# The order of the score tiles, the weighing and the projections within a step of an attention layer

## The chip, the cores and the metric

The kernel runs on one core of a Trainium2 chip. The metric is the time of one execution on the device in microseconds (us). Three runs of the kernel before took 1749.62 to 1753.74 us, with a median of 1753.68 us.

## The reference, cut to what matters

The program computes two transformer layers on x of 8 batches x 256 channels x 512 positions. Each layer is a cross attention on a context of the same shape and then a feed-forward part (64 routed experts in the first layer, a small routed network in the second). The change touches the two attentions only. One of them is, cut down:

```python
q = Wq @ layernorm(x[b]) + bq      # 256 x 512; 16 heads of 16 channels
k = Wk @ ctx[b] + bk               # layer 0 also rotates q and k
v = Wv @ ctx[b] + bv
scores = q[head].T @ k[head] * 0.25            # 512 x 512 for each of 16 heads
p = softmax(scores, axis=-1)
x[b] = x[b] + Wo @ (p @ v[head].T, all heads) + bo
```

## The kernel before, in words

`attention` (L225) is written out engine by engine: each engine runs its own list of instructions, and semaphores order the lists against each other. The kernel works on four heads at a time (a quad), and on 128 of 512 positions at a time; one such piece is a **step**. A quad has MT = 4 steps, a batch has 4 quads and so 16 steps, and the 8 batches have 128 steps in each layer. The position of a step in its quad is `at`, from 0 to 3.

The scores are made twice. `plain_scores` makes a tile of scores (128 queries x 512 keys, buffer `sc`) only to find each row's maximum; VectorE takes it (`maximum`, L835). This is done LEAD = 8 steps ahead. `turn_max` (L594) turns a quad's maxima from columns into rows by a product with the identity, once per quad, in the step with `at` 0; ScalarE copies the result out (`max_rows`, L744) and SyncE stores it beside the queries, so that it becomes one more row of them. `shifted_scores` makes the scores again, transposed and with the maximum already subtracted (buffer `st`); ScalarE takes their exponential (L774) into `probs`. `weigh` (L622) multiplies the values by these and sums over the four steps of a quad in `o_ps`. A column of ones in the values gives the denominators.

In each step TensorE makes four shifted tiles (two calls, `pair` 0 and 1, of two tiles each), four plain tiles (the same), one `weigh` of four products for the step before, and **half a projection unit**. A unit is a 128 x 512 tile of the queries, keys, values or the output projection of some batch (table UNITS, L552, L561, L572), summed in the bank `misc`; each quad has two, `one` and `two`, each made in two halves. Where a unit's batch doesn't exist, `keep_warm` makes a product of no use in its place (L633). ScalarE takes q, k and v units out of `misc` (`unit_out`, L728 and L737), VectorE takes output units out (L922). In layer 0 VectorE also shuffles the channels of each q and k unit (`shuffle_unit`, L827) for the rotation, as soon as ScalarE has taken it out.

**Rings.** `st` and `sc` have BANKS = 3 banks each, for four tiles in each step. So a shifted tile waits until the exponential of the shifted tile three before it is done (`exp_set`), and a plain tile until the maximum of the one three before it is done (`ring_free` on `max_set`). The fourth tile of a step thus waits on the first of the same step. The turned maxima take one place in the ring of `sc`, between the second and the third plain tile of a step with `at` 0, so that there the third plain tile waits on the first and the fourth on the second.

Two tiles of a call stand in different rows of the array (partitions 0 and 64, `at = ROWS * e`).

On the other engines the order of a step is fixed as well. ScalarE: the four exponentials, then (at 0) the copy of `o_ps` (L783, it waits for `weigh`) and `max_rows`, or (at 1 and 3) `unit_out`. VectorE: the four maxima, then (at 1 and 3) the shuffle or the output unit. The projection unit's first half waits until the unit before it is out of `misc` (`evacuated`).

Of the kernel before, what the change touches and what calls it, by code (L numbers as in the profile page):

```python
# [224 lines left out]
def attention(nc, tag, dram, X, mem, scale, rows, collected, norm, following, start_on_pool=None):  # L225
# [7 lines left out]
    with ExitStack() as ctx:  # L233
# [88 lines left out]
        def unit_of(b, quad, second):  # L322

            name, ahead = UNITS[quad][second]
            return (name, b + ahead) if 0 <= b + ahead < B else None
# [30 lines left out]
        def evacuated(name, b):  # L356

            if name == "bo":
                return bo_set, 1
            if name[0] == "v":  # L360
                return vz_set, 2 * b + int(name[1]) + 1
            if name[0] == "o":
                return x_set, 2 * b + int(name[1]) + 1
            return qf_set, number(name, b) + 1
# [166 lines left out]
        def _(pe):  # L531
# [45 lines left out]
            def plain_scores(gs, pair):  # L577

                b, quad, nt = gs // STEPS, gs // MT % QUADS, gs % MT
                p, i = b % 2, 2 * quad + pair  # L580
                if nt == 0 and pair == 0 and quad % 2 == 0:
                    for stack in stacks_in.values():
                        pe.wait_ge(stack, STACK_DMAS * (2 * b + quad // 2 + 1))
                for e in range(2):
                    at = ROWS * e
                    ring_free(pe, sc_use[gs, 2 * pair + e])
                    pe.matmul(sc[:, sc_use[gs, 2 * pair + e] % BANKS, :],  # L587
                              qst[p][at:at + SCORE_K, i, 128 * nt:128 * (nt + 1)],
                              kst[p][at:at + SCORE_K, i, :], start=True, stop=True).then_inc(sc_made, 1)

            def turn_max(q):
                pe.wait_ge(max_set, 16 * (q + 1))
                ring_free(pe, t_use[q])
                pe.matmul(sc[0:16, t_use[q] % BANKS, 0:128], mx[q % 2][:], ident[:], start=True, stop=True)\  # L594
                  .then_inc(t_made, 1)

            def shifted_scores(g, pair):

                b, quad, mt = g // STEPS, g // MT % QUADS, g % MT
                p, i, n = b % 2, 2 * quad + pair, QUAD * g + 2 * pair  # L600
                if mt == 0 and pair == 0:
                    q = g // MT
                    pe.wait_ge(mrow_in[q % 2], 32 * (q // 2 + 1))
                for e in range(2):
                    at = ROWS * e
                    if n + e >= BANKS:
                        pe.wait_ge(exp_set, n + e - BANKS + 1)
                    pe.matmul(st[:, (n + e) % BANKS, :], kst[p][at:at + SHIFT_K, i, 128 * mt:128 * (mt + 1)],  # L608
                              qst[p][at:at + SHIFT_K, i, :], start=True, stop=True).then_inc(st_made, 1)

            def weigh(g):

                b, quad, mt = g // STEPS, g // MT % QUADS, g % MT
                q = g // MT
                pe.wait_ge(exp_set, QUAD * g + 4)
                if mt == 0:
                    if quad == 0:
                        pe.wait_ge(vz_set, 2 * (b + 1))
                    if q > 0:
                        pe.wait_ge(u_set, q)  # L620
                for j in range(QUAD):
                    mm = pe.matmul(o_ps[32 * j:32 * (j + 1), :], vz[b % 2][:, mt, QUAD * quad + j, :],  # L622
                                   probs[g % PROBS][:, j, :], start=(mt == 0), stop=(mt == MT - 1))
                mm.then_inc(pv_done, 1)
# [5 lines left out]
            def keep_warm(bank, times, columns):  # L630

                for _ in range(times):
                    pe.matmul(bank[:, 0:columns], wk[:, 0, 0:128],  # L633
                              wk[:].rearrange("p c o -> p (c o)")[:, 0:columns], start=True, stop=True)
# [35 lines left out]
            def unit_half(unit, c):  # L670
                nonlocal last_unit
                if unit is None:
                    pe.wait_ge(*evacuated(*last_unit))
                    keep_warm(misc, 1, C)
                    return
                if c == 0:
                    pe.wait_ge(*evacuated(*last_unit))
                product(*unit, misc, c)
                last_unit = unit

            def step(g):
                b, quad, at, q = g // STEPS, g // MT % QUADS, g % MT, g // MT
                gs = g + LEAD
                one, two = unit_of(b, quad, 0), unit_of(b, quad, 1)
                shifted_scores(g, 0)
                if gs < B * STEPS:
                    plain_scores(gs, 0)
                if at == 0:
                    if g > 0:
                        weigh(g - 1)  # L690
                elif at == 1:
                    unit_half(one, 1)
                else:
                    unit_half(two, at - 2)
                if at == 0 and q + 1 < QUADS * B:
                    turn_max(q + 1)
                shifted_scores(g, 1)
                if gs < B * STEPS:
                    plain_scores(gs, 1)
                if at == 0:  # L700
                    unit_half(one, 0)
                else:
                    weigh(g - 1)

            for g in range(B * STEPS):
                step(g)
# [1170 lines left out]
```

## Time and profile before

| | |
|---|---|
| median of 3 runs | 1753.68 us |
| profiled execution, its own time | 1754.07 us |
| its span in the trace | 1752.1 us |
| TensorE busy | 1667.3 us, 95% of the span |
| VectorE busy | 1097.0 us, 63% |
| ScalarE busy | 857.1 us, 49% |
| attention of layer 0, steady part | from 92 to 478 us |
| attention of layer 1, steady part | from 1160 to 1560 us |

A row of a timeline has the start in us from the span's start, the length in us, the engine, the line in the kernel, the operation, what it writes and reads, how many instructions are merged in the row, and in brackets how long the engine had been idle before it and for whom it waited. PE is TensorE's matmul, PEld its loading of weights, DVE is VectorE, ACT ScalarE, SPq the queue of SyncE. A pair of tiles is one row with x2. The products of `weigh` and of the units appear as two records each. The names carry a0 for the attention of layer 0 and a1 for that of layer 1.

### The profile page before, as it was taken

The page shows a single profiled execution, that of the slowest core. Times are in us where ns is not written, and L with a number is a line of the kernel's source. Part 1 is how long each engine was busy: PE and PEld are TensorE (multiplying, and loading weights), DVE is VectorE, ACT ScalarE, POOL GpSimd, SP SyncE. Part 2 cuts the span into 40 slices and gives each one's busy share as a digit, 9 for nine tenths or more (in the row PEclk, how much of TensorE's full clock was granted, in tenths as well). Part 3 has the DMA queues.
Part 4 walks back from the last instruction along what each step waited for, and adds up shares of the span by engine and source line. Part 5 has one row for each costly group of instructions (what it writes and reads, how often), then busy time and mean ns, then how long its engine had stood idle before and what let it go on. Part 6 is the DMA issues. An engine that isn't in the chain of part 4 may idle for free. (4 is left out here: it accounts for less than half of the span.)

```text
span 1752.1 us, 28217 instructions
## 1 busy us (share of the span) xinstructions
PE 1667.3 (95%) x9208; PEld 887.1 (51%) x9208; DVE 1097.0 (63%) x2380; ACT 857.1 (49%) x1650; POOL 745.3 (43%) x669
## 2 busy tenths in 40 slices
PE   9899999999998998799999977899999999998998
PEld 6333333333337886688888853333333333336664
DVE  5987888788875777122222248587888787873221
ACT  1377766776662433122222210477666666663443
POOL 5847565756000776211111137767666733000000
PEclk9899999999999999899999989799999999998999
DMA  7454555455208100599999858888887855204000
GB/s 199 78 95 102 113 113 97 92 112 101 54 22 297 34 25 19 187 341 354 347 351 351 311 167 163 145 142 159 160 161 142 156 107 102 57 20 157 0 0 12
DMA packets 121216, 247.30 MB, mean 141 GB/s; under 512 B 24466, under 2 KB 25874, under 8 KB 120724
## 3 DMA queue, kind: packets, MB, share of 16 engines
q1 hardware_dynamic: 90804, 186.21, 40.5%
q0 software_dynamic: 20480, 42.04, 11.6%
q10 hardware_dynamic: 9824, 17.70, 2.8%
q8 instruction: 57, 0.93, 0.3%
q14 instruction: 51, 0.42, 0.1%
HBM read 153.05 MB, written 40.47 MB: 110 GB/s over the span
## 5 line engine op out<-in xcount | busy, mean ns | idle before, releaser
L835 DVE TENSOR_REDUCE a1mx<-a1sc 128x1 f32<-128x512 f32 x512 | 331.6, 683 | 93.8 <-PE a1sc L587 92.7
L835 DVE TENSOR_REDUCE a0mx<-a0sc 128x1 f32<-128x512 f32 x512 | 328.0, 683 | 80.5 <-PE a0sc L587 80.3
L774 ACT ACTIVATE a0probs<-a0st 128x512 f32<-128x512 f32 x512 | 277.6, 594 | 149.6 <-PE a0st L608 147.3
L774 ACT ACTIVATE a1probs<-a1st 128x512 f32<-128x512 f32 x512 | 277.6, 594 | 149.3 <-PE a1st L608 146.4
L1311 PEld LDWEIGHTS m0wide<-m0gxT,m0w 128*128 128x128 f32 x1536 | 183.6, 194 | 31.8 <-issue 31.8
L1311 PE MATMUL m0wide<-m0gxT,m0w 128*128 128x128 f32 x1536 | 184.1, 277 | 1.7 <-ACT m0gxT L1365 1.7
L1536 POOL DMA_INDIRECT m0gx<-token_rows,m0tokens x64 | 60.9, 952 | 237.2 <-PE m0tp L1290 226.2
L622 PE MATMUL a0o_ps<-a0probs,a0vz 128*32 128x512 f32 x1024 | 138.1, 612 | 0.2 <-ACT a0probs L774 0.2
L608 PE MATMUL a1st<-a1qst,a1kst 49*128 49x512 f32 x512 | 130.8, 504 | 7.6 <-DMA a1qst<-a1mrow 7.6
L622 PE MATMUL a1o_ps<-a1probs,a1vz 128*32 128x512 f32 x1024 | 137.5, 609 | 0.2 <-ACT a1probs L774 0.2
L608 PEld LDWEIGHTS a1st<-a1qst,a1kst 49*128 49x128 f32 x512 | 48.8, 185 | 175.3 <-ACT a1probs L774 129.5
L608 PEld LDWEIGHTS a0st<-a0qst,a0kst 49*128 49x128 f32 x512 | 48.8, 185 | 170.9 <-ACT a0probs L774 131.2
L608 PE MATMUL a0st<-a0qst,a0kst 49*128 49x512 f32 x512 | 130.5, 503 | 3.8 <-DMA a0qst<-a0mrow 3.8
L1372 ACT ACTIVATE m0sg<-m0wide 128x128 f32<-128x128 f32 x64 | 17.8, 278 | 237.4 <-PE m0wide L1311 237.4
L132 POOL DMA_INDIRECT X<-expert_rows,index x72 | 113.4, 1574 | 46.1 <-DMA X<-expert_rows,index 25.1
L1491 DVE TENSOR_TENSOR m0hx<-m0wide,m0sg 128x128 f32<-128x128 f32 x64 | 18.7, 292 | 171.7 <-ACT m0sg L1373 171.7
L587 PE MATMUL a1sc<-a1kst,a1qst 48*128 48x512 f32 x512 | 121.4, 426 | 5.0 <-DVE a1mx L835 3.6
L1526 POOL DMA_INDIRECT table<-m0choices,index x96 | 94.5, 984 | 71.1 <-issue 63.2
L587 PE MATMUL a0sc<-a0kst,a0qst 48*128 48x512 f32 x512 | 120.8, 420 | 3.6 <-DVE a0mx L835 1.4
L1483 DVE TENSOR_SCALAR m0eo<-m0down,m0tokens 128x512 f32<-128x512 f32 x64 | 48.0, 751 | 74.1 <-PE m0down L1300 71.0
L1002 POOL TENSOR_TENSOR a0shuf<-a0shuf,a0sin_t 128x512 f32<-128x512 f32 x30 | 38.5, 1282 | 113.9 <-DVE a0shuf L827 113.9
L587 PEld LDWEIGHTS a1sc<-a1kst,a1qst 48*128 48x128 f32 x512 | 61.1, 189 | 27.1 <-DVE a1mx L835 12.2
(274 smaller groups left out, 2703.3 us busy)
## 6 DMA issues: line engine op xcount, KB each, us to landing
m0w<-in_gate_up SPq DMA_DIRECT2D x64, 768.0 KB, 6.2
m0w<-in_down SPq DMA_DIRECT2D x64, 256.0 KB, 6.8
expert_rows<-m0eo ACTq DMA_DIRECT2D x64, 256.0 KB, 7.2
a0kst<-a0halves SPq DMA_DIRECT2D x96, 128.0 KB, 4.2
a1kst<-a1halves SPq DMA_DIRECT2D x96, 128.0 KB
a0qst<-a0halves SPq DMA_DIRECT2D x93, 128.0 KB, 4.5
a1qst<-a1halves SPq DMA_DIRECT2D x93, 128.0 KB, 5.8
m0w<-in_down SPq DMA_DIRECT2D x64, 128.0 KB, 8.3
```

Of the source, the lines that this page charges most:

```text
L132: pool.indirect_dma_start(out=self.X[:, CT * b + t, :], out_offset=None, in_=self.mem["expert_rows"], in_offset=self.offset(CT * b + t, k) ...
L587: pe.matmul(sc[:, sc_use[gs, 2 * pair + e] % BANKS, :], qst[p][at:at + SCORE_K, i, 128 * nt:128 * (nt + 1)], kst[p][at:at + SCORE_K, i, :] ...
L608: pe.matmul(st[:, (n + e) % BANKS, :], kst[p][at:at + SHIFT_K, i, 128 * mt:128 * (mt + 1)], qst[p][at:at + SHIFT_K, i, :], start=True, sto ...
L622: mm = pe.matmul(o_ps[32 * j:32 * (j + 1), :], vz[b % 2][:, mt, QUAD * quad + j, :], probs[g % PROBS][:, j, :], start=(mt == 0), stop=(mt ...
L774: nc.scalar.activation(probs[g % PROBS][:, 2 * pair + e, :], st[:, n % BANKS, :], ACT.Exp, scale=scale).then_inc(exp_set, 1)
L835: dve.tensor_reduce(mx[q % 2][:, col:col + 1], sc[:, sc_use[gs, j] % BANKS, :], AX.X, ALU.max, negate=True).then_inc(max_set, 1)
L1002: pool.tensor_tensor(sh, sh, sin_t[:], ALU.mult).then_inc(pool_chain, 1)
L1311: mm = pe.matmul(wide[p][:, 128 * m:128 * (m + 1)], w1[r][:, k, 128 * m:128 * (m + 1)], gxT[p][:, k, :], start=(k == 0), stop=(k == KT - 1))
L1483: dve.tensor_scalar(eo[p][:], down[p][:], weight_of, None, ALU.mult).then_inc(eo_set, 1)
L1491: dve.tensor_tensor(hx[p][:, 0, :], wide[p][:, 128:256], sg[:, 0, :], ALU.mult)
L1526: pool.indirect_dma_start(out=table, out_offset=bass.IndirectOffsetOnAxis(index[:, t, k:k + 1].bitcast(U32), 0), in_=choices[:, t, k, :], ...
L1536: pool.indirect_dma_start(out=gx[e % GATHERED][:], out_offset=None, in_=token_rows, in_offset=bass.IndirectOffsetOnAxis(tokens[:, e, 0:1]. ...
```

## The change

Within a step TensorE's list is written in another order; nothing is added or removed. Before, the two calls of score tiles are apart: after the first pair of shifted and of plain tiles comes half a unit (with `at` 0: the weighing), and after the second pair the weighing (with `at` 0: half a unit). Now both pairs of shifted and of plain tiles come in one sequence, with the turn still between them where `at` is 0; then the weighing, then half a unit. The other engines' lists are as they were.

```diff
--- before.py
+++ after.py
@@ -685,22 +685,15 @@
                 shifted_scores(g, 0)
                 if gs < B * STEPS:
                     plain_scores(gs, 0)
-                if at == 0:
-                    if g > 0:
-                        weigh(g - 1)
-                elif at == 1:
-                    unit_half(one, 1)
-                else:
-                    unit_half(two, at - 2)
                 if at == 0 and q + 1 < QUADS * B:
                     turn_max(q + 1)
                 shifted_scores(g, 1)
                 if gs < B * STEPS:
                     plain_scores(gs, 1)
-                if at == 0:
-                    unit_half(one, 0)
-                else:
+
+                if g > 0:
                     weigh(g - 1)
+                unit_half((one, two)[at // 2], at % 2)
 
             for g in range(B * STEPS):
                 step(g)
```

**A step with the turn (at 0), TensorE, layer 0.** a0st are shifted tiles, a0sc plain tiles (and the turned maxima, from ident), a0o_ps the weighing, a0misc the unit. Before:

```order
L608 MATMUL a0st<-a0qst0,a0kst0 128x512 x2
L587 MATMUL a0sc<-a0kst1,a0qst1 128x512 x2
L622 MATMUL a0o_ps<-a0probs1,a0vz0 32x512 x4
L594 MATMUL a0sc<-ident,a0mx1 16x128
L608 MATMUL a0st<-a0qst0,a0kst0 128x512 x2
L587 MATMUL a0sc<-a0kst1,a0qst1 128x512 x2
L552 MATMUL a0misc<-a0context0,a0wk 128x512
```

Now:

```order
L608 MATMUL a0st<-a0qst0,a0kst0 128x512 x2
L587 MATMUL a0sc<-a0kst1,a0qst1 128x512 x2
L594 MATMUL a0sc<-ident,a0mx1 16x128
L608 MATMUL a0st<-a0qst0,a0kst0 128x512 x2
L587 MATMUL a0sc<-a0kst1,a0qst1 128x512 x2
L622 MATMUL a0o_ps<-a0probs1,a0vz0 32x512 x4
L552 MATMUL a0misc<-a0context0,a0wk 128x512
```

The four products of the weighing have moved from ahead of the turn to behind the second pair of plain tiles; the half unit was and is at the end.

**The step behind it (at 1), TensorE.** Before:

```order
L608 MATMUL a0st<-a0qst0,a0kst0 128x512 x2
L587 MATMUL a0sc<-a0kst1,a0qst1 128x512 x2
L552 MATMUL a0misc<-a0context0,a0wk 128x512
L608 MATMUL a0st<-a0qst0,a0kst0 128x512 x2
L587 MATMUL a0sc<-a0kst1,a0qst1 128x512 x2
L622 MATMUL a0o_ps<-a0probs2,a0vz0 32x512 x4
```

Now:

```order
L608 MATMUL a0st<-a0qst0,a0kst0 128x512 x2
L587 MATMUL a0sc<-a0kst1,a0qst1 128x512 x2
L608 MATMUL a0st<-a0qst0,a0kst0 128x512 x2
L587 MATMUL a0sc<-a0kst1,a0qst1 128x512 x2
L622 MATMUL a0o_ps<-a0probs2,a0vz0 32x512 x4
L552 MATMUL a0misc<-a0context0,a0wk 128x512
```

The half unit has moved from between the pairs to behind the weighing. With `at` 2 and 3 it is the same.

**The last eight steps of a layer, which have no plain tiles, TensorE, end of layer 0.** Before:

```order
L608 MATMUL a0st<-a0qst1,a0kst1 128x512 x2
L622 MATMUL a0o_ps<-a0probs2,a0vz1 32x512 x4
L608 MATMUL a0st<-a0qst1,a0kst1 128x512 x2
L572 MATMUL a0misc<-a0att,a0wo 128x512
L608 MATMUL a0st<-a0qst1,a0kst1 128x512 x2
L622 MATMUL a0o_ps<-a0probs0,a0vz1 32x512 x4
L622 MATMUL a0o_ps<-a0probs1,a0vz1 32x512 x4
```

Now:

```order
L608 MATMUL a0st<-a0qst1,a0kst1 128x512 x4
L622 MATMUL a0o_ps<-a0probs2,a0vz1 32x512 x4
L572 MATMUL a0misc<-a0att,a0wo 128x512
L608 MATMUL a0st<-a0qst1,a0kst1 128x512 x4
L622 MATMUL a0o_ps<-a0probs0,a0vz1 32x512 x4
L572 MATMUL a0misc<-a0att,a0wo 128x512
L622 MATMUL a0o_ps<-a0probs1,a0vz1 32x512 x4
```

Four shifted tiles stand in one run, where half a unit stood between two and two.

## Rows read from the trace of the kernel before

**Rows 1.** The page of the profiled execution: section 1, all engines.

```profile
PE 1667.3 (95%) x9208; PEld 887.1 (51%) x9208; DVE 1097.0 (63%) x2380; ACT 857.1 (49%) x1650; POOL 745.3 (43%) x669
```

**Rows 2.** Stretches: us, PE, PEld, DVE, ACT, POOL busy, granted clock, DMA, GB/s.

```profile
56.00:64.00 8.00, 7.00 (x18) 2.57 (x18) 6.95 (x13) 3.38 (x7) 7.44 (x7) 0.65 0.16 42
92.00:478.00 386.00, 381.90 (x2064) 139.24 (x2062) 311.31 (x533) 272.30 (x527) 221.38 (x192) 1.00 0.48 97
```

**Rows 3.** Timeline, TensorE, one step and the next one's start: start, length, instruction.

```profile
258.24 0.50 PE L608 MATMUL a0st<-a0qst,a0kst 49*128 49x512 f32 x2
258.58 0.39 PE L587 MATMUL a0sc<-a0kst,a0qst 48*128 48x512 f32 x2
258.90 1.06 PE L622 MATMUL a0o_ps<-a0probs,a0vz 128*32 128x512 f32 x8
259.90 0.50 PE L608 MATMUL a0st<-a0qst,a0kst 49*128 49x512 f32 x2
260.55 1.13 PE L561 MATMUL a0misc<-a0wv,a0context 128*128 128x256 f32 x4
261.62 0.50 PE L608 MATMUL a0st<-a0qst,a0kst 49*128 49x512 f32 x2
```

**Rows 4.** Timeline, ScalarE and VectorE in the same step.

```profile
258.78 1.08 ACT L774 ACTIVATE a0probs<-a0st 128x512 f32<-128x512 f32 x2 [0.64 <-PE a0st L608]
259.00 1.29 DVE L835 TENSOR_REDUCE a0mx<-a0sc 128x1 f32<-128x512 f32 x2 [0.43 <-PE a0sc L587]
```

**Rows 5.** Timeline, TensorE, a step that turns the maxima.

```profile
267.35 1.06 PE L622 MATMUL a0o_ps<-a0probs,a0vz 128*32 128x512 f32 x8
268.23 0.38 PE L594 MATMUL a0sc<-ident,a0mx 128*16 128x128 f32 x2
268.54 0.50 PE L608 MATMUL a0st<-a0qst,a0kst 49*128 49x512 f32 x2
```

**Rows 6.** Timeline, last steps of layer 0: a ring wait on the exponential.

```profile
496.36 2.01 ACT L774 ACTIVATE a0probs<-a0st 128x512 f32<-128x512 f32 x4
496.47 1.02 PE L608 MATMUL a0st<-a0qst,a0kst 49*128 49x512 f32 x2
496.99 0.18 PEld L608 LDWEIGHTS a0st<-a0qst,a0kst 49*128 49x128 f32 x1 [0.34 <-ACT a0probs L774]
497.42 1.06 PE L622 MATMUL a0o_ps<-a0probs,a0vz 128*32 128x512 f32 x8
...
500.02 1.06 PE L622 MATMUL a0o_ps<-a0probs,a0vz 128*32 128x512 f32 x8
```

**Rows 7.** Timeline, layer 0: a projection, its shuffle and a wait on a maximum.

```profile
252.18 0.69 ACT L728 ACTIVATE a0qf<-a0misc,a0biases 128x512 f32<-128x512 f32 x1
253.05 0.75 DVE L827 STREAM_SHUFFLE a0shuf<-a0qf 128x512 f32<-128x512 f32 x1
253.69 2.56 DVE L835 TENSOR_REDUCE a0mx<-a0sc 128x1 f32<-128x512 f32 x4
255.02 0.18 PEld L587 LDWEIGHTS a0sc<-a0kst,a0qst 48*128 48x128 f32 x1 [0.41 <-DVE a0mx L835]
```

**Rows 8.** Timeline, TensorE, beginning of layer 0: idle time, and then longer instructions.

```profile
59.02 0.79 PE L587 MATMUL a0sc<-a0kst,a0qst 48*128 48x512 f32 x1 [0.70 <-DVE a0mx L835]
...
66.05 1.93 PE L622 MATMUL a0o_ps<-a0probs,a0vz 128*32 128x512 f32 x8
```

**Rows 9.** Timeline, TensorE: turns: a batch of layer 0; a batch of layer 1, its last quad's.

```profile
196.48 0.38 PE L594 MATMUL a0sc<-ident,a0mx 128*16 128x128 f32 x2
...
253.87 0.38 PE L594 MATMUL a0sc<-ident,a0mx 128*16 128x128 f32 x2
...
1258.69 0.38 PE L594 MATMUL a1sc<-ident,a1mx 128*16 128x128 f32 x2
...
1303.26 0.38 PE L594 MATMUL a1sc<-ident,a1mx 128*16 128x128 f32 x2
...
1317.32 0.38 PE L594 MATMUL a1sc<-ident,a1mx 128*16 128x128 f32 x2
```

## The prediction, made before the changed kernel ran

> **What bounds the kernel now.** I read the page's section 1 first. TensorE is busy for 95% of the span, VectorE for 63% and ScalarE for 49% [rows 1]. A mean over stages proves little, so I next took the steady part of layer 0's attention as a stretch: of 386 us TensorE is busy for 381.90, VectorE for 311.31 and ScalarE for 272.30, at a granted clock of 1.00 (the 2.4 GHz level) [rows 2]. There TensorE sets the pace and hardly ever stands still; VectorE, at 81%, is not far behind. A change of order in TensorE's list can only matter through what it makes TensorE wait for, or through what one instruction costs behind another.
>
> The timeline shows both. A step takes 261.62 - 258.24 = 3.38 us: a pair of shifted tiles 0.34, a pair of plain tiles 0.32, the weighing 1.00 (to the next pair of tiles at 259.90), both pairs again 0.65, half a unit 1.07 [rows 3]. The other two engines work in two bursts per step. ScalarE starts 0.54 us after the first shifted pair starts and needs 1.08 for two exponentials; VectorE starts 0.42 after the plain pair starts and needs 1.29 for two maxima [rows 3, 4]. Between one pair of a kind and the next lie 259.90 - 258.24 = 1.66 us, and both engines fit their two tiles into that. So the three banks of each ring are enough, with little to spare. The reader is to see here that the long work (weighing, unit) between the pairs is the time in which the rings are emptied.
>
> **The change, part by part.** No instruction is added or removed, and no DMA is moved. Moved are the half unit (at 1 to 3) and the weighing (at 0) to behind the second pairs. I take time zero at a step's first shifted pair and follow it.
>
> *Plain step.* Without waits, the second shifted pair would start at 0.66 and the weighing at 0.34 + 0.32 + 0.65 = 1.31. But the fourth shifted tile waits on the first one's exponential. That one starts at 0.54. From an exponential's start to the weight load that it released the trace has 496.99 - 496.36 = 0.63, and from that load of a single tile to the next product 497.42 - 496.99 = 0.43 [rows 6]. So the load comes at 0.54 + 0.63 = 1.17 and what is behind it at 1.60. The fourth plain tile waits on the first one's maximum. Two maxima take 1.29 and four 2.56, so 0.635 each further one [rows 4, 7]; from the start of the first maximum to the load released by the second are 255.02 - 253.69 = 1.33 [rows 7], so for one it is 0.70. It starts at 0.34 + 0.42 = 0.76, and its load comes at 1.46 at the earliest. The shifted ring thus rules: last pair at 1.60, weighing at 1.60 + 0.33 = 1.93. The lower bound is 1.46 + 0.43 = 1.89, the upper one (both waits behind each other) 1.60 + 0.43 = 2.03.
>
> Something is won back. A weighing followed by the turn takes 268.23 - 267.35 = 0.88 instead of 1.00 followed by score tiles [rows 3, 5]. Now the half unit follows, which is a product of full height as the turn is. I take 0.88; the other bound is 1.00. Step: 1.93 + 0.88 + 1.07 = 3.88, against 3.38.
>
> *Step with the turn.* The turned maxima take a ring place, so the fourth plain tile waits on the second maximum: its load comes at 0.76 + 1.33 = 2.09, the weighing at 2.52, the step takes 4.47. The turn's own 0.31 [rows 5] lies inside the wait.
>
> *Step behind a unit's end (at 2 and 0).* The unit now ends with the step, and is taken out at the beginning of the next: ScalarE from about 0.10 to 0.79 (0.69 long [rows 7]; the start is an estimate from a unit's 1.13 us length against its 1.07 us share of the step [rows 3] and ScalarE's reaction of 0.04 behind a pair that is 0.50 long). This delays the first exponential to about 0.70 for q and k units: the load comes at 1.33, the last pair at 1.76, the weighing at 2.09, and the step takes 4.04. In layer 0 it is worse: VectorE has the shuffle next in its list, ahead of the maxima. It starts 253.05 - (252.18 + 0.69) = 0.18 after ScalarE's end, and its next maximum 0.64 after that [rows 7], so at 0.79 + 0.18 + 0.64 = 1.61 and not 0.76. The fourth plain tile's load comes at 2.31, the weighing at 2.74, the step takes 4.69; with the turn (load at 1.61 + 1.33 = 2.94) 5.32. Value units (a shorter copy) and output units (VectorE free again at about 0.76) I cost at nothing; their cover is the 0.76 itself, and if it is missed a step is 0.1 longer, in 4 of 16 steps.
>
> *Sum.* A quad of plain steps takes 3 x 3.88 + 4.47 = 16.11; with q and k units in layer 0 2 x 3.88 + 4.69 + 5.32 = 17.77, in layer 1 2 x 3.88 + 4.04 + 4.47 = 16.27. A batch has two of either. Layer 0: 67.8 against 253.87 - 196.48 = 57.4 [rows 9], so +10.4. Layer 1: 64.8 against 1317.32 - 1258.69 = 58.6. That one holds some 58.6 - 4 x 14.06 = 2.4 above four quads like its last (1303.26 to 1317.32 [rows 9]), which I put down to VectorE's extra work in its beginning; kept, the batch grows by 8.6 us, swallowed by 6.2; I take 7.3. Five batches in each layer are complete: 52 + 36 = 88. The other three have ten quads with plain tiles per layer. In layer 0 three of them carry q and k units, at 10.4/2 - 1.9 = 3.3 each, the rest 1.9: 23; layer 1: ten at 7.3/4 = 1.8: 18. The last eight steps have no plain tiles: the weighing comes at 1.60, where 500.02 - 497.42 = 2.60 us went to a whole step [rows 6] in which the ring already held one pair for 0.95 instead of 0.34; I estimate +0.5 each, bounds 0.2 and 0.9, so 8 for 16 steps. Sum: 88 + 23 + 18 + 8 = 137 us. The profiled execution took 1754.07 us for a span of 1752.1, and the median of the runs is 1753.68, so the two can be used alike. 1754 + 137 = 1891 us.
>
> *Hidden.* The copy of o_ps now begins about 3.5 us into the step with the turn, and the turned maxima are copied behind it, near 4.3. The next step's first plain tile needs their bank at 4.47 + 0.34 = 4.8: just in time. Their store is wanted three steps later. No step of POOL or SyncE is late, since the steps they count by have become longer.
>
> The Trainium skill ("TensorE: Matmul & The Clock Gate", Part 2, on loading weights) says that weight loads may be pulled ahead of running products but that products stay in program order. By that rule nothing behind a waiting tile, the weighing included, can fill the hole; the trace agrees, since the weighing at 497.42 stands behind the waiting tile [rows 6] although its own inputs were long ready.
>
> **The rivals.**
>
> *The clock falls.* At the beginning of layer 0 TensorE waits 0.70 us for a maximum after other short waits, and the next products are longer: a weighing record of 1.93 us against 1.06 [rows 8, 3]. The stretch around it has a mean granted clock of 0.65, so it was partly at the 1.2 GHz level [rows 2]. The changed kernel has a hole of 0.6 us in every step, and of 1.4 in those behind a shuffle. Against it: each step also has 1.95 us of dense work, and the hole is no longer than in steps which kept the clock elsewhere. If one step in each shuffled quad half (26 in layer 0) runs at half clock, it takes 0.87 + 1.07 + about 0.5 = 2.4 us more: 26 x 2.4 = 62, so 1953 us.
>
> The Trainium skill has a rule for this (the same page, "A second HAM failure mode: psum-queue depth-cycling"): short idle times between groups of products, made by cycling through PSUM banks, can make the clock swing. By that rule the rival would be the likelier outcome; no row here shows holes of this pattern in steady state.
>
> *Not slower.* One change of kind between score tiles and full products goes in three of four steps, which is worth the 0.12 above. If both waits were covered, because the engines answer a burst faster than a lone pair, the step would be 3.26: 180 x 0.12 = 22 us less, 1732 us. It decides if the first exponential releases the fourth tile by 0.66 rather than 1.17. Against it stands every exponential of the trace [rows 4, 6].
>
> **How the numbers follow.** The forecast has 0.80, the fallen clock 0.14, not slower 0.06. The forecast's bounds: 0.15 us less in 240 steps gives 1855; the weighing at 1.00 adds 22 and layer 1's 2.4 us kept adds 7, so 1920. The range reaches towards the clock's case: 1852 to 1948. What one measurement here can tell from no change is about 0.3%: faster by more 0.04, within it 0.02, slower 0.94.
>
> **What would show it.** Right: shifted tiles waiting for ScalarE and plain ones for VectorE at the head of TensorE's waits, some 0.5 us per step; steps of 3.9, turns 4.5, and 4.7 and 5.3 behind a shuffle; the weighing at 0.88; clock 1.00. Wrong: a mean step near 3.4, a stretch in steady state with a granted clock under 0.95, or a total outside the range.

## The result

| | before | changed |
|---|---|---|
| median of the runs (4 each) | 1753.71 us (1749.62 to 1754.16) | 1953.06 us (1949.78 to 1965.26) |
| profiled execution | 1754.07 us | 1949.78 us |
| its mean granted clock of TensorE | 0.973 | 0.955 |

The changed kernel is slower: ratio 1.1155, 95% interval 1.1103 to 1.1208. The forecast was 1891 us with a range of 1852 to 1948. The direction is right; the loss is 199 us where 137 were forecast, and the time lies outside the range.

The page of the changed kernel, its span and section 1:

```profile
span 1947.9 us, 28217 instructions
PE 1805.9 (93%) x9208; PEld 939.0 (48%) x9208; DVE 1089.5 (56%) x2380; ACT 840.7 (43%) x1650; POOL 745.0 (38%) x669
```

Against [rows 1] TensorE has the same 9208 products, and yet is busy for 139 us more. That isn't more work: the end of a product's record is modelled, so part of the waiting shows as length, and products at the lower level of the clock, as shown below, are longer. The busy share fell by two points only, and from it alone a reader would not find the 196 us between the two spans. The steady stretches and the distances between starts tell more.

TensorE's waits for the two rings (engine, line, for whom: us in total, times, longest):

```profile
PE a0st L608 <- ACT a0probs L767: 23.8, 92, 0.5
PE a1st L608 <- ACT a1probs L767: 23.7, 92, 0.5
PE a0sc L587 <- DVE a0mx L828: 14.2, 29, 0.8
PE a1sc L587 <- DVE a1mx L828: 7.1, 12, 1.2
```

In the same view of the kernel before, no wait of a shifted tile for an exponential is listed (in the last steps of [rows 6] one shows at the weight load alone); now those waits are at the head of the list, 92 in each layer, with waits for maxima beside them. The four sum to 69 us only, since just the part in which no record runs is counted.

A plain step of layer 0 (the row's columns as ahead of the prediction):

```profile
246.84 0.50 PE L608 MATMUL a0st<-a0qst,a0kst 49*128 49x512 f32 x2
247.37 2.06 ACT L767 ACTIVATE a0probs<-a0st 128x512 f32<-128x512 f32 x4 [0.72 <-PE a0st L608]
247.61 2.48 DVE L828 TENSOR_REDUCE a0mx<-a0sc 128x1 f32<-128x512 f32 x4 [2.01 <-PE a0sc L587]
248.02 0.18 PEld L608 LDWEIGHTS a0st<-a0qst,a0kst 49*128 49x128 f32 x1 [0.65 <-ACT a0probs L767]
248.78 1.06 PE L622 MATMUL a0o_ps<-a0probs,a0vz 128*32 128x512 f32 x8
249.78 1.12 PE L552 MATMUL a0misc<-a0context,a0wk 128*128 128x512 f32 x2
250.83 0.50 PE L608 MATMUL a0st<-a0qst,a0kst 49*128 49x512 f32 x2
```

This is the forecast step, almost to the figure. ScalarE starts 0.53 us after the first pair and VectorE 0.77; the load of the fourth shifted tile comes at 248.02 - 246.84 = 1.18 (forecast 1.17), the weighing at 1.94 (forecast 1.93). But the weighing then takes 249.78 - 248.78 = 1.00 and not 0.88, and the step 250.83 - 246.84 = 3.99 instead of 3.88; before it was 3.38 [rows 3].

The step with the turn ahead of it:

```profile
242.19 0.50 PE L608 MATMUL a0st<-a0qst,a0kst 49*128 49x512 f32 x2
243.03 2.57 DVE L828 TENSOR_REDUCE a0mx<-a0sc 128x1 f32<-128x512 f32 x4 [1.58 <-PE a0sc L587]
244.79 1.07 PE L622 MATMUL a0o_ps<-a0probs,a0vz 128*32 128x512 f32 x8
245.78 1.13 PE L552 MATMUL a0misc<-a0context,a0wk 128*128 128x512 f32 x2
246.84 0.50 PE L608 MATMUL a0st<-a0qst,a0kst 49*128 49x512 f32 x2
```

The weighing comes at 244.79 - 242.19 = 2.60 (forecast 2.52), takes 0.99 again, and the step 4.65 (forecast 4.47). VectorE starts its first maximum at 243.03 - 242.19 = 0.84, and not at the 0.76 of a plain step, and the 0.08 is passed on to the weighing. In nearly all turn steps of both layers that aren't behind a shuffle it starts at 0.83 to 0.85.

The step behind it, in which the take-out and the shuffle of a key unit stand in the way:

```profile
250.94 0.69 ACT L721 ACTIVATE a0qf<-a0misc,a0biases 128x512 f32<-128x512 f32 x1 [1.50 <-PE a0misc L552]
251.81 0.73 DVE L820 STREAM_SHUFFLE a0shuf<-a0qf 128x512 f32<-128x512 f32 x1
252.17 0.50 PE L608 MATMUL a0st<-a0qst,a0kst 49*128 49x512 f32 x1 [0.38 <-ACT a0probs L767]
252.43 2.46 DVE L828 TENSOR_REDUCE a0mx<-a0sc 128x1 f32<-128x512 f32 x4
253.16 0.50 PE L587 MATMUL a0sc<-a0kst,a0qst 48*128 48x512 f32 x1 [0.48 <-DVE a0mx L828]
253.59 1.62 PE L622 MATMUL a0o_ps<-a0probs,a0vz 128*32 128x512 f32 x8
255.13 2.07 PE L552 MATMUL a0misc<-a0xn,a0wq 128*128 128x512 f32 x2
257.14 0.59 PE L608 MATMUL a0st<-a0qst,a0kst 49*128 49x512 f32 x2
```

ScalarE takes the unit out from 0.11 to 0.80 of the step, the shuffle starts at 0.98 and the first maximum at 1.60 (forecast 0.79, 0.97, 1.61). The fourth plain tile comes at 2.33 and the weighing at 2.76 (forecast 2.31 and 2.74). Then comes what the forecast held unlikely: the weighing takes 1.54 instead of 1.00 and the unit 2.01 instead of 1.05, and with the next pair the old length begins to come back. The granted clock was at 0.50 between 254 and 257 us, its lower level (1.2 GHz). In [rows 8] the same sign stood behind idle times at the beginning of layer 0.

Stretches of the changed kernel: us, then busy us of PE, PEld, DVE, ACT and POOL, the granted clock, share and rate of DMA. Both attentions without their beginnings, then a piece of layer 1, and last, for comparison, layer 1's steady part in the kernel before:

```profile
92.00:600.00 508.00, 473.33 (x2140) 172.48 (x2140) 319.15 (x558) 274.15 (x545) 221.67 (x192) 0.94 0.38 74
1240.00:1740.00 500.00, 470.14 (x2223) 175.84 (x2221) 339.49 (x614) 285.15 (x569) 225.49 (x182) 0.97 0.55 108
1510.00:1535.00 25.00, 25.00 (x76) 10.03 (x78) 9.70 (x20) 10.39 (x20) 17.85 (x14) 0.50 0.68 126
...
1160.00:1560.00 400.00, 393.15 (x2110) 142.95 (x2108) 325.89 (x580) 278.73 (x541) 201.17 (x162) 1.00 0.64 124
```

Layer 0 had a granted clock of 1.00 in its steady part before [rows 2] and has 0.94 now, and layer 1 went from 1.00 to 0.97. In layer 0's stretch, read us by us, the clock falls 12 times, and each fall begins 1 to 3 us behind the start of a shuffle; there are 26 shuffles in it. Ten of the falls last between 3 and 4 us, the others 10 and 14. The third row is a piece of the single fall in layer 1's stretch. It lasts about 31 us, from 1506 to 1537; in the piece shown the clock is at 0.50 of its full rate, and TensorE has no idle time at all. Its start, and a step inside of it:

```profile
1506.77 0.79 PE L587 MATMUL a1sc<-a1kst,a1qst 48*128 48x512 f32 x1 [1.15 <-DVE a1mx L828]
...
1518.69 0.79 PE L608 MATMUL a1st<-a1qst,a1kst 49*128 49x512 f32 x2
1521.41 1.93 PE L622 MATMUL a1o_ps<-a1probs,a1vz 128*32 128x512 f32 x8
1525.28 0.79 PE L608 MATMUL a1st<-a1qst,a1kst 49*128 49x512 f32 x2
```

The fall begins behind a wait of 1.15 us for a maximum, in the part of a batch in which VectorE also makes the moments (sums for the layernorm) of a later batch. Four other batches of layer 1 have such a wait of 1.13 or 1.14 us, at 1302.57, 1370.62, 1438.67 and 1586.83, and no fall behind it, so a long hole makes a fall possible and not certain. At the lower level a step takes 1525.28 - 1518.69 = 6.59 us instead of 4.0.

### The profile page after: what moved, and what is told of

It reads as the page before. It is cut to its first block and busy times, and to the rows that moved or that the text cites. A ratio compares the mean times of both kernels' runs of the same rounds, so it can differ in the third digit from the quotient of the medians.

```text
span 1947.9 us, 28217 instructions
## 1 busy us (share of the span) xinstructions
PE 1805.9 (93%) x9208; PEld 939.0 (48%) x9208; DVE 1089.5 (56%) x2380; ACT 840.7 (43%) x1650; POOL 745.0 (38%) x669
## 5 line engine op out<-in xcount | busy, mean ns | idle before, releaser
L767 ACT ACTIVATE a0probs<-a0st 128x512 f32<-128x512 f32 x512 | 264.4, 603 | 160.5 <-PE a0st L608 160.5
L767 ACT ACTIVATE a1probs<-a1st 128x512 f32<-128x512 f32 x512 | 264.5, 603 | 131.6 <-PE a1st L608 131.4
L608 PE MATMUL a1st<-a1qst,a1kst 49*128 49x512 f32 x512 | 176.4, 490 | 30.3 <-ACT a1probs L767 23.7
L608 PE MATMUL a0st<-a0qst,a0kst 49*128 49x512 f32 x512 | 176.5, 490 | 25.5 <-ACT a0probs L767 23.8
L587 PE MATMUL a0sc<-a0kst,a0qst 48*128 48x512 f32 x512 | 169.2, 459 | 17.1 <-DVE a0mx L828 14.2
L587 PE MATMUL a1sc<-a1kst,a1qst 48*128 48x512 f32 x512 | 165.7, 457 | 9.3 <-DVE a1mx L828 7.1
L608 PEld LDWEIGHTS a0st<-a0qst,a0kst 49*128 49x128 f32 x512 | 72.3, 189 | 166.2 <-issue 90.4
L608 PEld LDWEIGHTS a1st<-a1qst,a1kst 49*128 49x128 f32 x512 | 71.9, 189 | 166.3 <-issue 92.3
L587 PEld LDWEIGHTS a0sc<-a0kst,a0qst 48*128 48x128 f32 x512 | 74.0, 191 | 56.1 <-DVE a0mx L828 42.2
L587 PEld LDWEIGHTS a1sc<-a1kst,a1qst 48*128 48x128 f32 x512 | 73.6, 191 | 42.1 <-DVE a1mx L828 28.9
```

The source lines that it names most:

```text
L587: pe.matmul(sc[:, sc_use[gs, 2 * pair + e] % BANKS, :], qst[p][at:at + SCORE_K, i, 128 * nt:128 * (nt + 1)], kst[p][at:at + SCORE_K, i, :] ...
L767: nc.scalar.activation(probs[g % PROBS][:, 2 * pair + e, :], st[:, n % BANKS, :], ACT.Exp, scale=scale).then_inc(exp_set, 1)
```

## The experiments

Theory A is the one of the prediction, with the clock added: TensorE waits in each step for the first exponential and the first maximum of the same step, and the longer of these holes make the clock fall. Its rivals are named with each run. Each ratio is to runs of the kernel before on the same chip, with its 95% interval.

**Filling the hole** (`fill`). The changed order, with a product of no use in the place of the hole, written into the bank that the next tile overwrites:

```diff
+                spare = QUAD * g + 2
+                if spare >= BANKS:
+                    pe.wait_ge(exp_set, spare - BANKS + 1)
+                keep_warm(st[:, spare % BANKS, :], 1, C)
                 shifted_scores(g, 1)
```

> The changed order, with one product of no use (256 columns, 0.63 us) put between the first pairs and the second shifted pair, where TensorE stands still for about that long. Theory A (the holes of the rings let the clock fall; that costs some 35 us): the hole is filled, the second shifted pair starts at 0.66 + 0.63 = 1.29 us of the step instead of 1.18, a step is 0 to 0.1 us longer, the granted clock of both attentions goes back to 1.00 after their beginnings, and the kernel takes about 1920 us, less than the 1950 to 1965 of the changed kernel though it has 1/7 more products. Theory B (the clock falls for another reason, or its fall costs nothing): 1950 to 1975 us.

Measured: 1919.39 us (1917.11 to 1921.61), ratio 1.0952 (1.0929 to 1.0975). A kernel with a product more in every step is faster than the changed one. (The page has 9720 records of products instead of 9208, so one in 18 more and not 1/7.) Its steady stretches have the full clock, though TensorE had to do more:

```profile
92.00:600.00 508.00, 500.17 (x2486) 190.28 (x2478) 338.47 (x574) 301.43 (x575) 223.26 (x194) 1.00 0.39 76
1240.00:1740.00 500.00, 495.83 (x2483) 189.08 (x2483) 350.73 (x606) 300.89 (x574) 211.83 (x172) 1.00 0.54 104
```

A step of it, TensorE:

```profile
302.53 0.40 PE L587 MATMUL a0sc<-a0kst,a0qst 48*128 48x512 f32 x2
302.86 0.70 PE L633 MATMUL a0st<-a0wk 128*128 128x256 f32 x2
303.49 0.50 PE L608 MATMUL a0st<-a0qst,a0kst 49*128 49x512 f32 x2
304.15 1.07 PE L622 MATMUL a0o_ps<-a0probs,a0vz 128*32 128x512 f32 x8
306.21 0.50 PE L608 MATMUL a0st<-a0qst,a0kst 49*128 49x512 f32 x2
```

The product of no use takes the place from 302.86 to 303.49, and the step takes 306.21 - 302.19 = 4.02, where 302.19 is the start of the pair ahead of the first row shown. So the work of 0.63 us costs this step 0.03 us: it lies in the hole. From turn to turn a quad of layer 0 takes 17.4 to 17.5 us, as the quads of the changed kernel without a fall do. Theory A holds: the filled hole wins 1953 - 1919 = 34 us, and by the second set of runs below 1941 - 1919 = 22. The clock's part of the loss is a little more than that, as the added products cost something too; at 0.01 to 0.03 us in each of 256 steps, an estimate, 3 to 8 us.

**One half of the change each** (`units_only`, `turn_only`). In the one, only the half units of steps at 1 to 3 are moved behind the weighing:

```diff
-                if at == 0:
-                    if g > 0:
-                        weigh(g - 1)
-                elif at == 1:
-                    unit_half(one, 1)
-                else:
-                    unit_half(two, at - 2)
+                if at == 0 and g > 0:
+                    weigh(g - 1)
...
-                if at == 0:
-                    unit_half(one, 0)
-                else:
-                    weigh(g - 1)
+                if at:
+                    weigh(g - 1)
+                unit_half((one, two)[at // 2], at % 2)
```

> Only the half units of steps at 1 to 3 are moved behind the weighing; steps with the turn are as before. Theory A (ring waits in each step): 180 plain steps of 4.0 instead of 3.4 to 3.5 us are +95, the delayed take-out and shuffle +10, the last steps +8, the clock +5 to +25: 1870 to 1890 us. Theory B (most of the loss comes from the steps with the turn, in which the weighing is moved): under 1820 us.

In the other, only the weighing of steps at 0 is moved:

```diff
-                if at == 0:
-                    if g > 0:
-                        weigh(g - 1)
-                elif at == 1:
+                if at == 1:
                     unit_half(one, 1)
-                else:
+                elif at > 1:
                     unit_half(two, at - 2)
...
+                if g > 0:
+                    weigh(g - 1)
                 if at == 0:
                     unit_half(one, 0)
-                else:
-                    weigh(g - 1)
```

> Only the weighing of steps at 0 is moved behind the second pairs; steps at 1 to 3 are as before. Theory A: 60 steps of 4.65 instead of 3.75 us, +54, nothing more behind a shuffle, since the unit ends in the middle of the step before as it did; the clock stays at 1.00 in the steady parts: 1805 to 1820 us. Theory B (the turn steps carry most of the loss): over 1870 us.

Measured: 1883.64 us, ratio 1.0773 (1.0726 to 1.0820), within theory A's figures, and 1804.35 us, ratio 1.0303 (1.0283 to 1.0322), 0.65 us below their lower end. The parts nearly add up: 7.7% and 3.0% make 10.8%, the whole change measured 10.6 and 11.6% in its two sets. So the loss is in steps of both kinds, and not in one place. The clock did not stay up throughout in the steady parts of `turn_only`: it falls twice, for between 3 and 4 us, at 356 and 1462.

**Half of the work on ScalarE and VectorE** (`half_after`, and `half_before` as its control). Exponentials and maxima go over 256 of 512 columns, the other half of `probs` is filled once, and so the results of these two kernels are not right:

```diff
-                dve.tensor_reduce(mx[q % 2][:, col:col + 1], sc[:, sc_use[gs, j] % BANKS, :], AX.X, ALU.max,
+                dve.tensor_reduce(mx[q % 2][:, col:col + 1], sc[:, sc_use[gs, j] % BANKS, 0:C], AX.X, ALU.max,
...
-                    nc.scalar.activation(probs[g % PROBS][:, 2 * pair + e, :], st[:, n % BANKS, :], ACT.Exp,
+                    nc.scalar.activation(probs[g % PROBS][:, 2 * pair + e, 0:C], st[:, n % BANKS, 0:C], ACT.Exp,
```

> The changed order, with exponentials and maxima over 256 of 512 columns (the other half of the probabilities is filled once with other data, so half of the work of ScalarE and VectorE in the tiles is left out). Theory A (TensorE waits for the first exponential and the first maximum of the same step): the load of the fourth shifted tile comes about 0.2 us earlier, the turn steps shorten by 0.6 us, the clock does not fall: 1815 to 1840 us. Theory B (the cost is in the array itself, in eight score tiles in one run): within 10 us of the changed kernel, 1940 to 1965 us.

> The order of before, with exponentials and maxima over 256 of 512 columns, as a control for the changed order with the same edit. Theory A (TensorE sets the pace of before with hardly a wait): 1725 to 1750 us, 5 to 25 us less, from the steps with the turn behind a shuffle and from the steps where VectorE has other work. Theory B (the halves alone are worth over 60 us in any order): under 1695 us.

Measured: 1828.03 us, ratio 1.0439 (1.0420 to 1.0458), and 1710.02 us, ratio 0.9767 (0.9752 to 0.9782). TensorE's work is the same in these two and in the two full kernels. With full tiles the new order costs about 200 us, with half ones 118; the eight score tiles in one run are thus not what costs, the answer of the other engines is. The clock is at 1.00 in the steady parts of both layers with `half_after`, so its part of the loss is gone as well, and the difference isn't the ring waits' alone. A step of the changed order with halves:

```profile
304.96 0.50 PE L608 MATMUL a0st<-a0qst,a0kst 49*128 49x512 f32 x2
305.53 0.90 PE L608 MATMUL a0st<-a0qst,a0kst 49*128 49x512 f32 x2
306.63 1.07 PE L622 MATMUL a0o_ps<-a0probs,a0vz 128*32 128x512 f32 x8
308.68 0.51 PE L608 MATMUL a0st<-a0qst,a0kst 49*128 49x512 f32 x2
```

The load of the fourth shifted tile comes 0.97 us into the step (at 305.93) instead of 1.18, the weighing at 306.63 - 304.96 = 1.67 instead of 1.94, and the step takes 3.72, so the time is where theory A put it. Even half an exponential doesn't close the hole, as 0.53 us of the 1.18 go by before ScalarE starts at all. The control missed its figures on the good side: 41 us less, not 5 to 25. The order of before is less free of waits than I said; with halves a batch of layer 0 takes 55.0 us (turn at 202.87 to turn at 257.90) instead of 57.4 and of layer 1 55.6 instead of 58.6 [rows 9].

**The shuffle later** (`shuffle_late_after`, `shuffle_late_before`). VectorE makes the shuffle of a q or k unit behind the first two maxima of the next step:

```diff
                 for j in range(QUAD):
                     if gs < B * STEPS:
                         maximum(gs, j)
                     next(moments, None)
-                if at == 1:
-                    unit_out(unit_of(b, quad, 0))
-                if at == 3:
-                    unit_out(unit_of(b, quad, 1))
+                    if j == 1:
+                        for unit in late:
+                            unit_out(unit)
+                        late.clear()
+                if at in (1, 3):
+                    unit = unit_of(b, quad, at // 2)
+                    if unit and unit[0] in QK:
+                        late.append(unit)
+                    else:
+                        unit_out(unit)
```

> The changed order; VectorE makes the shuffle of a q or k unit behind the first two maxima of the next step instead of ahead of them (layer 0 alone has shuffles). Theory A (the shuffle lengthens 26 steps by 0.8 us, and the long holes there let the clock fall in layer 0): 26 x 0.8 = 21 us less, and some 15 to 25 us of clock: 1900 to 1920 us, with a granted clock over 0.98 in layer 0. Theory B (the clock falls by the plain holes of 0.6 us): 21 us less or nothing, 1930 us or more, clock 0.94 as now.

Measured: 1911.14 us (1905.18 to 1924.30), ratio 1.0899 (1.0879 to 1.0919), 30 to 42 us less than the changed order without it. A quad of layer 0 now takes 16.6 to 16.7 us, 0.75 less than one without a fall took with the shuffle in front. Its steady stretches:

```profile
92.00:600.00 508.00, 480.90 (x2304) 179.38 (x2303) 342.20 (x583) 293.61 (x584) 223.54 (x195) 1.00 0.39 76
1240.00:1740.00 500.00, 468.81 (x2206) 172.92 (x2207) 337.89 (x600) 284.42 (x564) 210.02 (x170) 0.97 0.52 102
```

Layer 0 has its full clock back, with the plain holes still in each step: there the falls hang on the long holes behind a shuffle, not on those of 0.6 us. Layer 1 has no shuffles, so its lists are those of the changed kernel, and its clock is 0.97 as there. So theory A holds also in this narrower form, for layer 0.

> The order of before with the same later shuffle. Theory A: the turn steps behind a shuffle, which wait about 0.6 us for the second maximum, lose that wait: 13 x 0.6 = 8 us less, ratio 0.995 to 0.997. Theory B (the shuffle then holds up the third and fourth maximum just as much): ratio 1.000 within 0.002.

Measured, on the order of before: 1748.57 us (1746.53 to 1750.51), ratio 0.9983 (0.9974 to 0.9992). It is a gain, but 3 us instead of the 8 that theory A said: quads of 14.35 us become 14.07, and output quads of 14.77 us become 14.50. The wait of 0.41 us in [rows 7] goes; the other part of these quads had another cause, which the last run shows.

**Outputs taken out earlier** (`outputs_early`). The later shuffle on the order of before, and output units taken out behind the first two maxima of the same step:

```diff
                     if j == 1:
                         for unit in late:
                             unit_out(unit)
                         late.clear()
+                        if at in (1, 3) and quad == O_QUAD:
+                            unit_out(unit_of(b, quad, at // 2))
                 if at in (1, 3):
                     unit = unit_of(b, quad, at // 2)
                     if unit and unit[0] in QK:
                         late.append(unit)
-                    else:
-                        unit_out(unit)
```

> The order of before with the later shuffle, and in each layer's output quads VectorE takes an output unit out of its bank behind the first two maxima of the same step instead of behind all four. Theory A (TensorE waits 0.37 us for that bank in 12 steps): 4 us less than with the later shuffle alone, 1743 to 1746 us, ratio 0.995 to 0.9975 to before. Theory B (the take-out then delays the third maximum, which costs as much): 1747 to 1750 us.

Measured: 1742.31 us (1740.02 to 1743.85), ratio 0.9935 (0.9922 to 0.9948), faster than both kernels, and 6 us less than with the later shuffle alone (8 by the two ratios), where theory A said 4 and 1743 us at the least. VectorE and TensorE where an output unit ends:

```profile
282.70 1.29 DVE L835 TENSOR_REDUCE a0mx<-a0sc 128x1 f32<-128x512 f32 x2 [0.72 <-PE a0sc L587]
283.90 0.74 DVE L923 SCALAR_TENSOR_TENSOR X<-a0misc,a0bo_all,X 128x512 f32<-128x512 f32 x1
285.97 1.12 PE L572 MATMUL a0misc<-a0att,a0wo 128*128 128x512 f32 x2
```

The take-out starts at 283.90, while VectorE would otherwise be without a tile, and TensorE starts the next unit at 285.97, 0.33 us after its last plain pair and without a wait; with the later shuffle alone it waited there for 0.37 us. The output quads, 14.77 us before and 14.50 with the later shuffle, now take 14.07.

**The size of the next load** (`load_size`). The order of before, with a small product of no use ahead of each step's first pair, whose weights have 16 columns in every second quad and 128 in the others:

```diff
+                if g >= BANKS:
+                    cols = 16 if quad % 2 else 128
+                    pe.wait_ge(exp_set, QUAD * g - BANKS + 1)
+                    pe.matmul(st[0:cols, QUAD * g % BANKS, 0:128], wk[:, 0, 0:cols], ident[:],
+                              start=True, stop=True)
                 shifted_scores(g, 0)
```

> The order of before, with one more small product of no use (128 moving columns) behind each weighing or unit, ahead of the step's first pair: with 16 columns of weights in quads 1 and 3, with 128 in quads 0 and 2. Theory A (a weighing takes 0.88 us ahead of the turn because the turn's weights are 16 columns, loaded in 0.10 us): 0.88 before a small product of 16 columns, 1.00 before one of 128. Theory B (the kind decides, full product against score tile): 0.88 before both.

Measured, one run of 1803.01 us, whose trace is what it was made for:

```profile
241.39 1.07 PE L622 MATMUL a0o_ps<-a0probs,a0vz 128*32 128x512 f32 x8
242.27 0.38 PE L688 MATMUL a0st<-ident,a0wk 128*16 128x128 f32 x2
244.99 1.07 PE L622 MATMUL a0o_ps<-a0probs,a0vz 128*32 128x512 f32 x8
245.98 0.49 PE L688 MATMUL a0st<-ident,a0wk 128*128 128x128 f32 x2
```

A weighing ahead of a product with 16 columns of weights takes 242.27 - 241.39 = 0.88, and ahead of one with 128 columns 245.98 - 244.99 = 0.99. From 92 to 478 us the trace has 39 weighings of the first kind, all 0.88 or 0.89, and 40 of the second, all 0.99 or 1.00. Both small products are of full height, as the turn and the units are. Theory A holds: the width of the weights behind it decides, and the 0.88 of [rows 5] belonged to the turn's 16 columns alone.

**The changed kernel again** (`changed_again`).

> The changed kernel once more, for the spread of its clock. Theory A (falls of the clock hit or miss by where the holes come, each fall in layer 1 lasts tens of us): 1940 to 1970 us, with a mean clock of 0.940 to 0.960 and a spread between runs of over 0.5%, the slower runs those with the lower clock. Theory B (the clock's share is fixed): all runs within 0.3%.

Measured: 1941.36 us, ratio 1.1058 (1.1031 to 1.1085). The median is within theory A's figures, two runs and two of the clocks lie on the better side of them. The four runs and their clocks: 1933.92 (0.965), 1938.57 (0.964), 1944.15 (0.959), 1945.59 (0.960). The four of the result: 1949.78 (0.955), 1950.64 (0.953), 1955.48 (0.954), 1965.26 (0.943). From the first to the last that is 31 us for 0.022 of clock. Carried on at 14 us per 0.010, an estimate, the 0.975 of `fill` would be 1920 us, where that kernel is. The runs of the kernel before in these sets lie within 0.5%, those of this one within 1.6%; the clock goes with most of it. How many of the long falls there are differs too. In this profile layer 1 has one of 31 us from 1214 on, where the first one had its fall at 1506, and then keeps the full clock:

```profile
1245.00:1740.00 495.00, 463.52 (x2248) 173.70 (x2246) 346.24 (x617) 289.21 (x577) 223.90 (x181) 1.00 0.56 109
```

## Why the prediction was wrong, point by point

- **The ring waits** (right). The plain step's load at 1.17 and weighing at 1.93 were measured as 1.18 and 1.94, the shuffled ones' 2.31 and 2.74 as 2.33 and 2.76. `half_after` and `fill` show that it is the answer of the other engines, and that the hole is open to other work.
- **"I take 0.88"** (wrong; the first step that failed). The weighing was read from a row ahead of the turn and put ahead of a unit, because both are products of full height. `load_size` shows that the turn's narrow weights made the difference. The bound on the other side, 1.00, was the right one, and a weighing ahead of a unit takes 1.00, whatever the step. The sum used 0.88 in all 240 steps, those with the turn among them, so the miss is 0.12 x 240 = 29 us. The 22 that the forecast gave for this bound counted 180 steps.
- **The steps with the turn** (right in kind, short in size). 2.60 instead of 2.52 until the weighing: the first maximum starts at 0.84 and not at 0.76. Behind a shuffle nothing was missing here. That is 0.08 in some 47 of 60 steps, 4 us. The last steps: 3.23 us for 2.60 (weighing to weighing, 608.21 to 611.44), so +0.63 where +0.5 was estimated, 2 us.
- **The fall of the clock** (wrong; the second step that failed). It stood as a rival with a chance of 0.14, and it happened. The argument against it, that holes as long had kept the clock elsewhere, rested on no row of a step with a hole in each. Its price was too high for layer 0: there a short fall adds 19.08 - 17.41 = 1.7 us to a quad (turns at 334.71, 352.12 and 371.20), not 2.4, and it came behind 12 of 26 shuffles. That it would also come in layer 1, and last 31 us there, wasn't foreseen. Against the quads without a fall, the falls of the profiled execution add some 25 us in layer 0 and 12 in layer 1 (two quads of 20.60 and 26.12 us for 18.00 and 16.74), so 37 us; `fill` wins 22 to 34 net. The steady clock of 0.94 in layer 0 is also one of the signs of being wrong that the prediction had named. That the rival's own figure, 1953 us, is the measured median is chance: 62 us of it would have been the clock's.
- **The sum**: 137 + 29 + 6 + 37 = 209, against 1947.9 - 1752.1 = 196 between the two profiled executions. In the complete batches the corrected sum holds: without a fall layer 0 takes four quads of 17.4 to 17.5, so 69.7 us, +12.3 for a corrected 10.4 + 1.9 + 0.2 = 12.5, and layer 1 takes 1423.81 - 1355.76 = 68.1 (two of its turns), +9.5 for 7.3 + 1.9 + 0.3 = 9.5. The 1.9 is 0.12 in 16 steps, the 0.2 and 0.3 are 0.08 in the turn steps that aren't behind a shuffle. So the 13 us too many belong to what lies outside of them; which quads or beginnings give them isn't traced here.
- **"Not slower"** (didn't happen): the first exponential releases the fourth tile at 1.18, not 0.66.
- The Trainium skill's rule for holes made by cycling through PSUM banks ("TensorE: Matmul & The Clock Gate", "A second HAM failure mode: psum-queue depth-cycling") describes a clock that swings between its two levels. The trace agrees, with 0.94 and 0.97 in the steady stretches; but in layer 0 only behind the long holes, since with the later shuffle the plain ones leave it at 1.00.

What stays open: why only some of the long holes are followed by a fall, and why most falls of layer 0 end after some 3 us while some of layer 1 last 24 to 51 us (the changed order with the later shuffle has both), though TensorE has no idle time in the one looked at. No run was made for that.

## What to carry to other kernels

A ring of three banks with four tiles per step is only as good as the work between its halves: before tiles are put into one run, follow the first of them through the engine that empties it, and compare that with the run's length. A duration read between two neighbours belongs to the pair; before it is used elsewhere, ask what of the neighbour (here the width of its weights) made it. And where a change puts holes in a dense engine's list, give the clock its own term in the sum rather than a small chance; a product of no use in the hole measures that term in one run.

## What the runs showed of the hardware that was not expected

- A weighing (four products of 32 columns) takes 0.88 us to the next product's start if that one has 16 columns of weights and 0.99 to 1.00 if it has 128.
- A fallen clock can stay at its lower level for 31 us while TensorE is busy all the time (25.00 of 25.00 us looked at, granted clock 0.50), in a kernel in which ten other falls end after 3 to 4 us.
- A product of 0.63 us put into the hole of a step lengthens it by 0.03 us or less and is worth 22 to 34 us in all, as the clock stays up.
